# Issuing each scan's two matmuls twice in the sections that have scans and no scores

### What does this kernel compute?

```
x_norm = modulate(ln(x), shift_a, scale_a)
q, k, v = split(x_norm @ W_qkv + b_qkv)                 # 16 heads of 16
x = x + gate_a * (softmax(q @ k.T * scale) @ v) @ W_proj
q_c = ln(x) @ W_qc;  k_c, v_c = split(ln(context) @ W_kvc)
x = x + (softmax(q_c @ k_c.T * scale) @ v_c) @ W_cproj
h = gelu(modulate(ln(x), shift_m, scale_m) @ W_mlp1) @ W_mlp2
out = x + gate_m * h                                    # biases left out here
```

### Which lines change?

Where a section has scans and no scores, the loop over a scan's two halves runs over 0, 1, 0, 1 instead of 0, 1: the same two matmuls are issued again into the same bank. The release to VectorE is put on the last matmul of the loop. Sections with scores keep one pair of each.

```diff
-                    for i in range(NB):
+                    for i in (0, 1) if scores is not None else (0, 1, 0, 1):
                         if scans is not None:
                             n, row = scans + s, 64 * (1 - par)
                             if i == 0:
                                 wait(pe, s_scan_done, n - NSCAN + 1)
                             scanned = nc.tensor.matmul(
                                 scan_bank[n % NSCAN][:, i * N:(i + 1) * N],
                                 QS[s1][b1 % 2][row:row + 63, p, i * 128:(i + 1) * 128],
                                 KS[s1][b1 % 2][row:row + 63, p, :], start=True, stop=True)
-                            if i == NB - 1:
-                                scanned.then_inc(s_scan_full, 1)
...
                             if i == NB - 1:
                                 scored.then_inc(s_score_full, 1)
+                    if scans is not None:
+                        scanned.then_inc(s_scan_full, 1)
```

### Where does the old version spend its time?

One profiled execution on the slowest core, in us unless ns is written; L12 is line 12 of the kernel. 1 busy time (PEld: TensorE's weight loads), 2 busy tenths in 40 slices (PEclk: granted clock), 3 DMA queues, 4 the chain that ended last, 5 costly groups with the idle time before them and its releaser, 6 DMA issues.

```text
span 832.0 us, 19209 instructions
## 1 busy us (share of the span) xinstructions
PE 796.8 (96%) x6968; PEld 611.8 (74%) x6968; DVE 638.8 (77%) x1368; ACT 484.5 (58%) x921; POOL 391.5 (47%) x451
## 2 busy tenths in 40 slices
PE   5789899999999999999999999999999999999897
PEld 3567567778787877778787877778787877777676
DVE  5858988787888788787888788787878787864531
ACT  2163657657484856667474757557574747675242
POOL 3446345455455546465455546465455543441310
PEclk9689899999999999999999999999999999999798
DMA  7535464344344254344444354343444352211101
GB/s 268 167 92 158 141 174 120 106 135 115 116 114 154 80 130 135 105 146 102 123 114 148 78 130 138 106 139 104 128 116 141 78 144 87 67 52 51 27 1 39
DMA packets 92903, 95.05 MB, mean 114 GB/s; under 512 B 17993, under 2 KB 79562, under 8 KB 92426
## 3 DMA queue, kind: packets, MB, share of 16 engines
q1 hardware_dynamic: 91946, 92.77, 38.8%
q10 hardware_dynamic: 864, 1.07, 0.4%
HBM read 38.55 MB, written 4.32 MB: 52 GB/s over the span
## 4 chain that ended last, share of the span: by engine, by line
PE 87%; DVE 7%; issue 2%; SPq 2%; DMA 1%; POOL 1%; ACT 0%; DVEq 0%; POOLq 0%; ACTq 0%
PE bank L833 24%; PE scan L935 14%; PE pv L880 14%; PE bank L867 13%; PE bank L858 7%; PE score L945 7%; PE bank L847 5%; PE bank L807 2%; DVE MX_y L1300 2%; DMA OT<-in_bv 1%; SPq L477 1%; DVE MX_x L1300 1%; DVE xT_x L1159 1%; DMA MR<-d_st_x 0%; PE pv L792 0%
## 5 line engine op out<-in xcount | busy, mean ns | idle before, releaser
L1095 ACT ACTIVATE P<-score 128x512 f32<-128x512 f32 x512 | 282.3, 597 | 189.4 <-PE score L945 188.5
L1300 DVE TENSOR_REDUCE MX_x<-scan 128x2 fp32r<-128x512 f32 x256 | 166.9, 677 | 36.7 <-PE scan L935 36.5
L1300 DVE TENSOR_REDUCE MX_y<-scan 128x2 fp32r<-128x512 f32 x256 | 165.7, 683 | 23.9 <-PE scan L935 21.2
L833 PE MATMUL bank<-xT_y,W 128*128 128x256 f32 x960 | 132.5, 291 | 2.6 <-DVE xT_y L1161 2.5
L833 PEld LDWEIGHTS bank<-xT_y,W 128*128 128x128 f32 x960 | 122.0, 195 | 8.3 <-issue 3.7
L867 PE MATMUL bank<-w_down,HH 128*128 128x256 f32 x512 | 124.4, 388 | 0.0
L935 PEld LDWEIGHTS scan<-KS_y,QS_y 63*128 63x128 f32 x512 | 70.5, 188 | 53.1 <-DVE MX_y L1300 30.2
L935 PE MATMUL scan<-KS_y,QS_y 63*128 63x256 f32 x512 | 102.7, 314 | 5.2 <-DVE MX_y L1300 4.6
L867 PEld LDWEIGHTS bank<-w_down,HH 128*128 128x128 f32 x512 | 92.7, 189 | 19.9 <-issue 5.8
L935 PE MATMUL scan<-KS_x,QS_x 63*128 63x256 f32 x512 | 102.2, 316 | 3.9 <-DVE MX_x L1300 2.3
L945 PE MATMUL score<-QS_x,KS_x 64*128 64x256 f32 x512 | 100.5, 312 | 0.4 <-ACT P L1095 0.4
(11 more groups left out here) (139 smaller groups left out, 1248.5 us busy)
## 6 DMA issues: line engine op xcount, KB each, us to landing
KS_x<-SK SPq DMA_DIRECT2D x96, 128.0 KB, 3.0
KS_y<-SK SPq DMA_DIRECT2D x96, 128.0 KB, 2.6
QS_y<-SQ_y SPq DMA_DIRECT2D x96, 128.0 KB, 2.2
QS_x<-SQ_x SPq DMA_DIRECT2D x92, 128.0 KB, 2.3
x_in<-in_x SPq DMA_DIRECT2D x16, 256.0 KB, 3.2
tn_c<-in_ctxT SPq DMA_DIRECT2D x16, 256.0 KB, 2.8
c_in<-in_ctx SPq DMA_DIRECT2D x16, 256.0 KB, 3.0
gate_a<-d_gate SPq DMA_DIRECT2D x16, 256.0 KB, 4.1
```

The lines of the kernel that those rows point to most:

```text
L833: last = nc.tensor.matmul(to[:, i * N:(i + 1) * N], w[p][:, c, (blk + i) * 128:(blk + i + 1) * 128], xT[k][:, q, c, :], start=(n == 0), st ...
L1095: nc.scalar.activation(P[:, s % 8, :, :].rearrange("p a n -> p (a n)"), score_bank[s % 2][:, :], ACT.Exp, scale=SCALE).then_inc(s_exp, 1)
L1300: nc.vector.tensor_reduce(MX[s1][:, half, col:col + NB], scan_bank[n % NSCAN][:, :].rearrange("p (a n) -> p a n", a=NB), AXIS.X, ALU.max, ...
```

### How fast was the old version?

| what | value |
|---|---|
| median of 3 runs | 836.31 us (834.94 to 846.27) |
| the profiled execution's own time | 834.09 us |
| its span in the trace | 832.0 us |
| TensorE matmul busy | 796.8 us, 96% |
| VectorE busy | 638.8 us, 77% |
| scan matmuls, line 935 | 204.9 us busy, x1024 |
| VectorE maxima, line 1300 | 332.6 us busy, x512 |

### What happened to the run time?

Change in run time: +0.66%.

The changed kernel takes 838.41 us (median of 14 runs, 833.44 to 841.56), the kernel before, timed beside it, 831.86 us (14 runs, 826.32 to 846.27). The ratio is 1.0066, 95% interval 1.0042 to 1.0090: about 5.5 us slower. Ratios, and the fit further down, leave out executions over 1.5% above the fastest of the same kernel, two of the 14 before among them, so that the ratio gives less than the 6.6 us between the medians.

The account below looks back on a forecast made before the run. Three sections were taken as bound by TensorE and VectorE handing two scan banks back and forth. Costs of 6 to 8 us, weighed against a clock return given one half and a third, made 838.5 us, range 830 to 846.

Parts of the forecast that it names:

- The direct sum: Sections A at t=0, A at t=1 and B at t=16: repeats and later bank release cost 6 to 8 us together.
- sizes for a slot's repeat: In the three sections, a repeated pair adds 0.22 us a slot at full clock, 0.39 at half.
- the slots' longer alternation: A at t=0, half clock: later release lengthens eight slots by 0.2 to 0.39 us, three by 0.39; 3 to 4 us.
- Repeats fill those waits: B at t=16: filling TensorE's waits may hold the clock, saving 4 to 5 us; first section's repeats nearly free.
- the clock kept up in both sections: First and last section: strongest way to the faster side, clock kept at 2.4 GHz, about 832 us.
- The rival: Experiment's theory, A at t=0 alone: repeats keep half clock afterwards, 40 us there, 5 to 7 us slower; no chance given.

### Why was the prediction right in its sum of costs and wrong about the clock?

**Main cause.** The change is 5.5 us slower because the repeats lengthen TensorE's and VectorE's chain in the three sections that have scans and no scores (A at t=0 and t=1, B at t=16), and the clock gave little of it back. A straight line through the time of 139 executions against the time that each spent at half clock (0.36 us for each microsecond, one constant for each kernel) puts the repeats at 6.4 us (95%: 0.8 either way) at equal half-clock time. The clock returned about 1.2 us of them, 44.8 us at half clock in the mean instead of 48.0, and that return is not clear of noise (1.4 either way). With the repeats in A at t=0 alone the kernel took 835.83 us (ratio 1.0043), in B at t=16 alone 834.75 us (1.0041), in A at t=1 alone 831.63 us (0.9987); at equal half-clock time they cost 3.3, 1.9 and 1.7 us (0.9 each).

**The direct sum held.** It was put at 6 to 8 us slower; the fit gives 6.4. For A at t=1 it said about 1 and for B at t=16 0.7 + 1.6; measured 1.7 and 1.9. Its sizes for a slot's repeat were too large, and in the other direction a wait was missed. Eight scans of two slots took 0.68 us at full clock where four took 0.44, and 1.16 at half where four took 0.78, so a repeat cost 0.12 and 0.19 us a slot and not 0.22 and 0.39. But VectorE did not hide it in B at t=16. The reductions there had been back to back (four in 2.47 us); now TensorE's 0.74 us for a slot stood in the chain between them, and the section grew from 13.20 to 15.35 us.

**A at t=0: the right size by another way.** The prediction had 3 to 4 us from the slots' longer alternation, and took a cast of VectorE in that section, 6.71 us long, as a fixed length behind which two slots vanish. The cast has no such length: alone it takes 0.42 us, and it lasts until GpSimd's zeroings of three buffers end, unless it starts before the product w_gated that GpSimd computes ahead of them. The 2 us that the repeats add ahead of the cast vanish when it would have been held anyway, as in the profiled pair (cast 4.87 for 6.71 us), and cost some 4.5 to 5 us where it would have slipped through: from the first scan to the first projection matmul behind the cast it took 12.9 and 13.0 us in the two profiles without these repeats where it slipped through, 17.2 and 17.3 in the two where it was held, 17.5 in the changed kernel and 18.1 with these repeats alone. With the zeroings held until the cast was done, the repeats cost 1.2 us instead of 3.3; without any repeat, a cast kept behind w_gated cost 1.4 (0.9 each). That the 3.3 fell within 3 to 4 is luck.

**The step that failed: "Repeats fill those waits. Held up, TensorE would save about 4 to 5 us between 778 and 792 us".** This was given one half for the last section and a third for the first. In both the clock fell all the same. In the last one it fell 10.0 us after the first scan in the kernel before, 11.3 in the changed kernel and 9.2 with the repeats in B at t=16 alone, whose executions had 48.7 us at half clock for 48.0. In A at t=0 it fell 2.8 us after the first scan in the kernel before and 2.6 in the changed one, where it was at 0.50 while TensorE was busy for 10.00 of 10.00 us with doubled scans; with the repeats in that section alone the half-clock time was 47.3 us. The return that there was came with the repeats in A at t=1, where none was forecast: the three kernels that have them spent 43.1 us at half clock and the other five 47.6, 4.6 us less (2.3). How they do it is open. A hint from single executions: between 70 and 140 us the traces of those three have 0 to 3.4 us at half clock, of the other five 3.4 to 20.5.

What brings the clock back is open as well. The same part of the program ran at 0.50 from 47 to 57 us in the changed kernel, with TensorE busy for 9.84 of 10 us, and at 1.00 from 48 to 58 us in the kernel before, with 9.57, and no run shows what told the two apart. The Trainium skill, "TensorE: Matmul & The Clock Gate", Part 1, says that the slow clock is the default and that activity releases it. These traces do not contradict that, but the profile's busy time alone did not tell when.

**The time was luck.** The growth was forecast as 2.2 us (838.5 over 836.31) and measured as 5.5 by the ratio, 6.6 between the medians. The forecast time came out (838.41) because two errors offset each other: the median of before was 831.86 us over 14 runs and not 836.31 as over the first three. Nor did the 2.2 us follow from the prediction's own terms: 7 us of cost less half of 4.5 and a third of 3.5 leave 3.6, and by the same terms the clock kept up in both sections (7 less 3.5 and 4.5) gives about 835 us and not 832.

**The rival** that repeats in the first section hold the clock down afterwards, read from the one profiled execution (half clock to 67 us instead of 47, and that stretch 5.8 us longer), is not borne out: with those repeats alone the clock was back by 49 us and the half-clock time was 47.3 us in the mean for 48.0, and without them it once stayed down to 59 us. That execution, at 0.965, was the lowest in clock of the changed kernel's 14.

### What carries over to other kernels?

Work that is added to keep TensorE's clock up has to be paid where TensorE or the bank's release is last in line, and it pays back only if the clock follows; look for the granted clock in the section itself before counting on it. A long cast or copy of VectorE beside GpSimd's work is not a duration but a wait: look what ends it, as a small delay ahead of it can be free or cost the whole wait. Where executions differ in granted clock, compare the kernels at equal half-clock time as well as by their medians, and take no stretch's difference from a single pair of profiles.

### What was not expected of the hardware?

TensorE's granted clock stayed at 0.50 through 41 us in one execution of the changed kernel, with TensorE busy for 9.84 of 10 us in 47 to 57 us; in the kernel before the same part of the program ran at 1.00 from 48 us. A cast of VectorE that takes 0.42 us beside an idle GpSimd took 6.70 us as it began 0.07 us after a GpSimd instruction, and was held through three further ones; where it began ahead of that instruction it was done in 0.67 us.
